# Gathering, third normalization and attention rows in one pass over the tiles

### Which function is being tuned?

```python
def _layernorm(x, axis=-1, eps=1e-05):
    m = jnp.mean(x, axis=axis, keepdims=True)
    v = jnp.var(x, axis=axis, keepdims=True)
    return (x - m) / jnp.sqrt(v + eps)

def _L0_ffn_ref(x, ...):
    ...
    sel = jnp.take_along_axis(y_tok, top_idx[:, :, None], axis=1)
    out = (weights[:, :, None] * sel).sum(axis=1)
    return out.reshape(B, S, D)

def _L1_gnn_ref(x, W, a_src, a_dst, bias, edge_index):
    ...
    h = x @ W.T
    alpha_s = h @ a_src
    alpha_d = h @ a_dst
    e = jax.nn.leaky_relu(alpha_s[src] + alpha_d[dst], negative_slope=0.2)
    m = jax.ops.segment_max(e, dst, num_segments=N)
    p = jnp.exp(e - m[dst])
    s = jax.ops.segment_sum(p, dst, num_segments=N)
    alpha = p / s[dst]
    out = jax.ops.segment_sum(h[src] * alpha[:, None], dst, num_segments=N)
    out = jax.nn.relu(out + bias)
    return x + out

x = x + _L0_gnn_ref(_layernorm(x), ...)
x = x + _L0_ffn_ref(_layernorm(x)[None], ...)[0]
x = x + _L1_gnn_ref(_layernorm(x), W, a_src, a_dst, bias, edge_index)
x = x + _L1_ffn_ref(_layernorm(x)[None], ...)[0]
```

### Which lines change?

Three pieces of work become one function, `combine_rows`, in one phase whose loops over the tiles are written out. GpSimd reads the positions straight from `m.slot`, without copies by VectorE. For each tile VectorE adds the two answers, takes statistics and, one tile later, makes the scale and the offset; ScalarE takes the root (one column for each tile), writes the normalized tile, and then multiplies `m.x` by one plus the scale, which takes the place of GpSimd's addition. The products of W with the two attention vectors are computed once by VectorE and appended to W as two columns, so that the matmul of 258 columns gives the scalars too; VectorE's copies and reductions of the rows go. ScalarE copies the product from PSUM to `m.acc`, and SyncE stores the table's rows from there. `m.weight` and `m.slot` are allocated for the whole kernel.

```diff
@@ -1101,163 +1101,6 @@
                 after(dve, stored[b], 16 * k)
                 nc.vector.tensor_tensor(ans[b][:, :], p_y[b][:, 0:D], tile_of(b2s, e), ALU.add).then_inc(answered, 1)
             pipelined(dve, MB, [(3, in_twos(answer), NEX - 1), (0, in_twos(weigh), NEX - 1)], 4, m.block_expert)
-
-def combine_phase(nc, m, answers, shared=None):
...
-def attention_rows(nc, m, wg, a_src, a_dst, table, normed, shared=None):
...
@@ -2117,6 +1960,140 @@
                 act.wait_ge(stored[b], 16 * ((NT + 1 - b) // 2))
 
 
+def combine_rows(nc, m, answers, wg, a_src, a_dst, table, shared=None):
+
+    BUF = 5
+    with phase(nc, shared) as a:
+        w = a.sb("h_w", [B, 2, HC])
+        a_sd = a.sb("h_asd", [B, 2, D])
+        junk = a.sb("h_junk", [B, D])
+        eps = a.sb("h_eps", [T, 1])
+        got = [[a.sb(f"h_got{b}{g}", [T, D]) for g in range(2)] for b in range(BUF)]
+        stats = a.sb("h_stats", [T, NT, 6])
+        mv = a.sb("h_mv", [T, NT, 2])
+        root = a.sb("h_root", [T, NT])
+        scale = a.sb("h_scale", [T, NT])
+        lean = a.sb("h_lean", [T, NT])
+        more = a.sb("h_more", [T, NT])
+        ln = [a.sb(f"h_ln{b}", [T, D]) for b in range(2)]
+        lnT = [a.sb(f"h_lnT{b}", [B, 2, T]) for b in range(2)]
+        p_t = [a.ps(f"h_pt{b}", [B, 512]) for b in range(2)]
+        p_h = [a.ps(f"h_ph{b}", [T, 512]) for b in range(2)]
+        w_in, ready, added, chain, stat, rooted, scaled, chain_s, normed, turned, copied, mul, kept, chain_p, stored = (
+            a.sem("h_" + s) for s in ("w", "ready", "added", "chain", "stat", "rooted", "scaled", "chain_s", "normed",
+                                      "turned", "copied", "mul", "kept", "chain_p", "stored"))
+        got_in = m.indirect_sems(BUF)
+        block = a.block()
+
+        @block.sync
+        def _(sp):
+            sp.dma_start(w[:, :, 0:D], wg.rearrange("(k p) n -> p k n", p=B)).then_inc(w_in, 16)
+            sp.dma_start(a_sd[:, 0, :], row_to_all(a_src, B)).then_inc(w_in, 16)
+            sp.dma_start(a_sd[:, 1, :], row_to_all(a_dst, B)).then_inc(w_in, 16)
+            for t in range(NT):
+                sp.wait_ge(kept, t + 1)
+                sp.dma_start(table[t * T:(t + 1) * T, :], m.acc[:, t, :]).then_inc(stored, 16)
+            sp.wait_ge(stored, 16 * NT)
+
+        @block.gpsimd
+        def _(pool):
+            for t in range(NT):
+                after(pool, added, t - BUF + 1)
+                for g in range(2):
+                    nc.gpsimd.indirect_dma_start(
+                        out=got[t % BUF][g][:, :], out_offset=None, in_=answers,
+                        in_offset=bass.IndirectOffsetOnAxis(ap=m.slot[:, t + g * NT:t + g * NT + 1].bitcast(U32), axis=0)
+                    ).then_inc(got_in[t % BUF], 16)
+
+        @block.vector
+        def _(dve):
+            nc.vector.memset(eps[:, :], EPS).then_inc(ready, 1)
+            nc.vector.memset(m.acc[:, :, D + 1:D + 2], 1.0).then_inc(ready, 1)
+            dve.wait_ge(w_in, 48)
+            for k in range(2):
+                for i in range(2):
+                    nc.vector.tensor_tensor_reduce(out=junk[:, :], in0=w[:, k, 0:D], in1=a_sd[:, i, :], scale=1.0,
+                                                   scalar=0.0, op0=ALU.mult, op1=ALU.add,
+                                                   accum_out=w[:, k, D + i:D + i + 1]).then_inc(ready, 1)
+                    dve.wait_ge(ready, 3 + 2 * k + i)
+
+            def add(t):
+                x, b = m.x[:, t, :], t % BUF
+                step = steps(dve, chain, 3 * t)
+                dve.wait_ge(got_in[b], 32 * (t // BUF + 1))
+                step(nc.vector.scalar_tensor_tensor(out=x, in0=got[b][0][:, :], scalar=m.weight[:, t:t + 1], in1=x,
+                                                    op0=ALU.mult, op1=ALU.add))
+                last = nc.vector.scalar_tensor_tensor(out=x, in0=got[b][1][:, :], scalar=m.weight[:, NT + t:NT + t + 1],
+                                                      in1=x, op0=ALU.mult, op1=ALU.add)
+                last.then_inc(added, 1)
+                dve.wait_ge(added, t + 1)
+                step(nc.vector.bn_stats(stats[:, t, :], x))
+                step(nc.vector.bn_aggr(mv[:, t, :], stats[:, t, :]))
+                dve.sem_inc(stat, 1)
+
+            def scale_up(t):
+                c = slice(t, t + 1)
+                step = steps(dve, chain_s, t)
+                dve.wait_ge(rooted, t + 1)
+                step(nc.vector.reciprocal(scale[:, c], root[:, c]))
+                nc.vector.tensor_scalar(more[:, c], scale[:, c], 1.0, None, ALU.add).then_inc(scaled, 1)
+                nc.vector.scalar_tensor_tensor(out=lean[:, c], in0=mv[:, t, 0:1], scalar=-1.0, in1=scale[:, c],
+                                               op0=ALU.mult, op1=ALU.mult).then_inc(scaled, 1)
+            in_order(NT, [(0, add), (1, scale_up)])
+            dve.wait_ge(kept, NT)
+            link = chained(dve, chain_p)
+            link(nc.vector.tensor_tensor(m.peak[:, :], m.acc[:, :, D], m.to[:, :], ALU.add))
+            link(nc.vector.scalar_tensor_tensor(out=m.peak[:, :], in0=m.peak[:, :], scalar=0.2, in1=m.peak[:, :],
+                                                op0=ALU.mult, op1=ALU.max))
+
+        @block.scalar
+        def _(act):
+            act.wait_ge(ready, 2)
+
+            def take_root(t):
+                act.wait_ge(stat, t + 1)
+                nc.scalar.activation(root[:, t:t + 1], mv[:, t, 1:2], ACT.Sqrt, bias=eps[:, :]).then_inc(rooted, 1)
+
+            def norm(t):
+                act.wait_ge(scaled, 2 * t + 2)
+                after(act, turned, t - 1)
+                nc.scalar.activation(ln[t % 2][:, :], m.x[:, t, :], ACT.Identity, bias=lean[:, t:t + 1],
+                                     scale=scale[:, t:t + 1]).then_inc(normed, 1)
+                nc.scalar.activation(m.x[:, t, :], m.x[:, t, :], ACT.Identity, bias=lean[:, t:t + 1],
+                                     scale=more[:, t:t + 1])
+
+            def copy(t):
+                act.wait_ge(turned, t + 1)
+                after(act, mul, t - 1)
+                nc.scalar.copy(lnT[t % 2][:, :, :].rearrange("p k n -> p (k n)"), p_t[t % 2][:, 0:2 * T]).then_inc(copied, 1)
+
+            def keep(t):
+                act.wait_ge(mul, t + 1)
+                nc.scalar.copy(m.to[:, t:t + 1], p_h[t % 2][:, D + 1:D + 2])
+                nc.scalar.copy(m.acc[:, t, 0:D + 1], p_h[t % 2][:, 0:D + 1]).then_inc(kept, 1)
+            in_order(NT, [(0, take_root), (1, norm), (2, keep), (1, copy)])
+
+        @block.tensor
+        def _(pe):
+            def turn(t):
+                pe.wait_ge(normed, t + 1)
+                after(pe, copied, t - 1)
+                for j in range(2):
+                    last = nc.tensor.transpose(p_t[t % 2][:, j * T:(j + 1) * T], ln[t % 2][:, j * B:(j + 1) * B],
+                                               m.ident[0:T, 0:T])
+                last.then_inc(turned, 1)
+
+            def multiply(t):
+                if t == 0:
+                    pe.wait_ge(ready, 6)
+                pe.wait_ge(copied, t + 1)
+                after(pe, kept, t - 1)
+                for j in range(2):
+                    last = nc.tensor.matmul(p_h[t % 2][:, 0:HC], lnT[t % 2][:, j, :], w[:, j, :], start=(j == 0), stop=(j == 1))
+                last.then_inc(mul, 1)
+            in_order(NT, [(0, turn), (0, multiply)])
+
+
 class Mem:
 
 
@@ -2148,6 +2125,8 @@
         m.mlp_in = a.sem("mlp_in")
         m.kept = a
         m.src_i = a.sb("src_i", [B, EC], I32)
+        m.weight = a.sb("weight", [T, 2 * NT])
+        m.slot = a.sb("slot", [T, 2 * NT], I32)
         m.dst_pos = a.sb("dst_pos", [B, EC], I32)
         m.dst_local = a.sb("dst_local", [B, EC])
         with ExitStack() as first:
@@ -2201,8 +2180,6 @@
         with ExitStack() as moe:
             c = Pool_(nc, moe)
             m.expert = c.sb("expert", [T, 2 * NT])
-            m.weight = c.sb("weight", [T, 2 * NT])
-            m.slot = c.sb("slot", [T, 2 * NT], I32)
             m.block_expert = c.sb("block_expert", [1, MB], I32)
             m.b1s = c.sb("b1s", [B, NEX * 8])
             m.w1s = c.sb("w1s", [B, NEX * 2, HID])
@@ -2226,7 +2203,6 @@
             with phase(nc) as side:
                 expert_phase(nc, m, io["tokens"], io["answers"], io["ln_g_cols"], io["b2_row"], side)
                 scatter_records(nc, m, "sd_", io["recs2"], m.dst_pos, m.dst_local, m.src_i, None, side, MIDDLE)
-            combine_phase(nc, m, io["answers"])
         m.ln = a.sb("ln2", [T, NT, D])
         m.mlp = [a.sb(name, shape) for name, shape in (
             ("f_gw", [B, 2, NX]),
@@ -2250,8 +2226,7 @@
             m.peak = c.sb("peak", [T, NT])
             m.acc = c.sb("acc2", [T, NT, HC])
             with phase(nc) as side:
-                normed = normalize(nc, m, "l2_", m.ln, side)
-                attention_rows(nc, m, io["wg"], io["L1_gnn_a_src"], io["L1_gnn_a_dst"], io["table"], normed, side)
```

(5 more changed lines are left out.)

### What did one profiled run look like?

The page is one execution under the profiler, slowest core; times in us unless marked ns, Lnnn a source line. Parts: engine busy times, 40 slices in busy tenths (PEclk is TensorE's granted clock), DMA queues, the critical chain, the costliest instruction groups (busy, mean ns, idle before and its releaser), DMA issues. The chain is left out here.

```text
span 2922.5 us, 54097 instructions
## 1 busy us (share of the span) xinstructions
PE 2127.7 (73%) x10465; PEld 1583.2 (54%) x10466; DVE 1724.5 (59%) x5747; ACT 1033.6 (35%) x3490; POOL 1889.3 (65%) x2015
## 2 busy tenths in 40 slices
PE   1016798469999999996468999970576666657797
PEld 0002233158888888742468999970355454545455
DVE  8827860057777777666412222225788887878646
ACT  0002111046666666522202333320344454544432
POOL 3767777767766666476377777747377777777320
PEclk9559555579999999998558999995779898998899
DMA  7344344445544444425531111113244444446000
GB/s 253 68 100 99 75 97 88 76 101 130 126 116 119 117 118 119 75 75 184 191 84 45 38 37 38 37 37 83 60 105 105 106 105 106 105 106 123 9 15 30
DMA packets 404049, 270.44 MB, mean 93 GB/s; under 512 B 313337, under 2 KB 352309, under 8 KB 402902
## 3 DMA queue, kind: packets, MB, share of 16 engines
q0 software_dynamic: 82816, 146.48, 19.9%
q1 hardware_dynamic: 310018, 106.04, 15.3%
q10 hardware_dynamic: 11092, 16.66, 1.9%
HBM read 198.16 MB, written 70.14 MB: 92 GB/s over the span
## 5 line engine op out<-in xcount | busy, mean ns | idle before, releaser
L1306 POOL DMA_INDIRECT sb_a_got<-scratch_table,sb_a_rec x464 | 449.0, 968 | 175.5 <-issue 129.5
L561 POOL DMA_INDIRECT sb_m_got<-scratch_b_table,sb_m_tail x440 | 416.8, 947 | 194.3 <-issue 108.1
L1859 POOL DMA_INDIRECT scratch_recs<-sb_rec,sb_ss_pos x384 | 368.7, 960 | 137.0 <-issue 121.8
L1425 PE MATMUL ps_a_po<-sb_a_got,sb_a_probT 128*125 128x258 f32 x928 | 290.3, 441 | 187.5 <-issue 108.2
L380 POOL DMA_INDIRECT scratch_recs<-sb_sd_rec,sb_sd_pos x288 | 286.7, 996 | 100.8 <-issue 86.1
L1425 PEld LDWEIGHTS ps_a_po<-sb_a_got,sb_a_probT 128*125 128x125 f32 x928 | 177.4, 213 | 239.4 <-issue 151.3
L649 PE MATMUL ps_m_seg<-sb_m_msg,sb_m_oh 128*125 128x257 f32 x880 | 286.0, 407 | 11.3 <-issue 11.0
L639 PE MATMUL ps_m_pre<-sb_w1c,sb_m_attrT 128*128 128x256 f32 x880 | 263.6, 381 | 0.4 <-ACT sb_m_ohT L613 0.4
L587 DVE TENSOR_TENSOR sb_m_msg<-ps_m_pre,sb_m_got 128x256 f32<-128x256 f32 x440 | 186.5, 424 | 98.8 <-PE ps_m_pre L641 96.0
L595 DVE TENSOR_TENSOR sb_acc<-sb_acc,ps_m_seg 125x257 f32 x440 | 186.1, 423 | 57.2 <-issue 33.4
L1051 PEld LDWEIGHTS ps_e_ph<-sb_e_tokT,sb_e_wg 128*128 128x128 f32 x1792 | 214.2, 196 | 8.2 <-ACT sb_e_tokT L1073 5.4
(11 more groups left out here) (345 smaller groups left out, 4496.2 us busy)
## 6 DMA issues: line engine op xcount, KB each, us to landing
scratch_recs<-sb_fs_blank SPq DMA_DIRECT2D x22, 660.0 KB, 9.8
sb_m_attr<-scratch_recs SPq DMA_DIRECT2D x220, 64.0 KB
sb_rec<-in_edge_attr SPq DMA_DIRECT2D x26, 512.0 KB, 5.4
scratch_gates<-sb_hg_row ACTq DMA_DIRECT2D x25, 375.0 KB
sb_g_gate<-scratch_gates SPq DMA_DIRECT2D x25, 375.0 KB
sb_w1s<-in_L_ffn_W SPq DMA_DIRECT2D x8, 1024.0 KB
sb_w2s<-in_L_ffn_W SPq DMA_DIRECT2D x8, 1024.0 KB
sb_a_got<-scratch_table,sb_a_rec POOLq DMA_INDIRECT x464, 2.8
```

The costliest lines, as they stand in the source:

```text
L561: nc.gpsimd.indirect_dma_start(out=got[b][:, :], out_offset=None, in_=b_table, in_offset=bass.IndirectOffsetOnAxis(ap=tail[b // 2][:, b % ...
L1306: nc.gpsimd.indirect_dma_start(out=got[b][:, h, :], out_offset=None, in_=table, in_offset=bass.IndirectOffsetOnAxis(ap=rec[b][:, h, 1:2].b ...
L1425: last = nc.tensor.matmul(p_o[b % 2][:, 0:HC], probT[b % 4][:, h * T:(h + 1) * T], got[b][:, h, :], start=(h == 0), stop=(h == 1))
L1859: nc.gpsimd.indirect_dma_start(out=recs, out_offset=bass.IndirectOffsetOnAxis(ap=at.bitcast(U32), axis=0), in_=rec[b][:, g, :], in_offset= ...
```

### How long did it take before?

| what | value |
|---|---|
| median of three runs | 2915.53 us (2913.25 to 2919.38) |
| the profiled execution's own time | 2924.37 us |
| its span in the profile | 2922.5 us |
| busy: TensorE, VectorE, ScalarE, GpSimd | 2127.7, 1724.5, 1033.6, 1889.3 us |
| mean granted TensorE clock | 0.838 |

### What was predicted before the run?

GpSimd's gathers bound the stage: 75.5 us, plus 4.1 landing, 7 chain and 3.2 to attention's loads, make 89.8 instead of 145.4. With perhaps 1 us for positions, 2915.5 - 56.5 = 2859 us, range 2848 to 2880.

### Did it help?

Faster: a run takes 1.8% less time than it did.

The kernel after takes 2860.98 us (median of four runs, 2858.73 to 2863.33), the kernel before 2914.39 us in the same comparison: 53.4 us less, a ratio of 0.982 (95% interval 0.9801 to 0.9839), so the gain is under 2% and clear of the noise. The profiled execution after took 2861.97 us, with a span of 2860.1 us.

What follows compares the result with a forecast made beforehand.

Steps and rivals of the forecast that it cites:

- The gathers stay as they are: While answers are gathered: the change removes none of GpSimd's 50 indirect DMAs, so their 75.5 us stay.
- Every engine fits in the 3.1 us of a tile's gathers: Second pass under the gathers: VectorE 2.3 us a tile, ScalarE 2.5, TensorE 2.5 to 3, the last fitting narrowly.
- The loop of almost 4 us a tile between ScalarE and TensorE: In the merged pass: a ScalarE-TensorE loop of almost 4 us a tile would give the range's upper end, 2880 us.
- It fits only because of the two columns: VectorE in the merged pass: its 2.3 us a tile counted two additions, statistics and three small operations, no reductions.
- The end behind the last gather: Behind the gathers stay 4.1 us of landing, 7 of the last tile's chain and 3.2 to attention's loads.
- One microsecond for the copied positions: Ahead of the first gather: it no longer waits for copied positions, perhaps 1 us less.
- Two table loads for each tile, the way to a slower time: ScalarE's root and identity needing different tables: two 1.28 us loads a tile, 6.3 us a tile, 2937 us; slower 0.02.

### Why was the prediction right?

The main cause of the 53.4 us (2914.4 to 2861.0) is overlap: normalization, turning, product and keeping of the rows, which before stood as a pass of 64 us behind the gathers, now run while GpSimd issues the gathers. With the same instructions and only the order changed back, so that all answers were added before the first root, the kernel took 2908.7 us: 47.7 us came back, and it no longer differed from the kernel before, which took 2911.2 us beside it (ratio 0.9992, 0.9975 to 1.0009).

- **The gathers stay as they are: held.** The prediction took over the 75.5 us from the first gather's start to the last one's unchanged. Their first and last starts are 75.2 us apart after, with 1.205 us each as before. That they set the pace was shown by leaving out one of each tile's two gathers, and with it the second expert's answer: 24.1 us less, 2836.9 us.
- **Every engine fits in the 3.1 us of a tile's gathers: held, but the margins were mis-sized.** VectorE was put at 2.3 us; with half the gathers it ran at 2.16 a tile. TensorE was put at 2.5 to 3; its matmuls and transposes (41.0 and 13.9 us for 25 tiles) make 2.2 on average, 2.7 for a tile at the lower clock (2.08 and 0.63) and 1.5 at the higher (1.14 and 0.38). ScalarE was put at 2.5, by two passes of about 0.4 us. Those passes take 0.599 and 0.586 us, but neighbouring instructions overlap (one of 0.60 us started at 1963.86, the next at 1964.36), and with all answers added before the first root ScalarE made a tile in 1.94 us. With half the gathers VectorE set the pace and waited for nothing, so it, and not TensorE, is next in line, at the clock that TensorE was granted there (0.84). The loop of almost 4 us a tile between ScalarE and TensorE, which the upper end of the range stood for, did not arise.
- **It fits only because of the two columns: implied by the sum, and shown.** The prediction counted VectorE without the reductions. With the reductions left on VectorE inside the one pass, the additions came every 3.6 us and the kernel took 2874.3 us, 13.4 more than with the columns. Not all of that is VectorE's own work: that was 3.35 us for a tile without a wait, and it waited 7.1 us in all for TensorE's product, at a granted clock of 0.52. The columns in the old order, without the overlap, brought 9.9 us (2901.3).
- **The end behind the last gather: the term that missed.** It was put at 4.1 us for the last gather to land, 7 for the last tile's chain through all engines and 3.2 from the last row kept to attention's first loads, 14.3 in all. Measured are 5.6 (last gather's start to the last addition), 9.1 and 3.3, 18.1 in all. The first part took 4.2 to 4.3 us in the three kernels that store the table only behind the gathers; here the stores run beside the gathers, and the DMA engines moved 119 GB/s over the gathering stretch against 80 before. That the stores delay the landing was not tested. In the second part, two tiles walk the chain: the scale of the last tile but one is made only behind the last addition (reciprocals at 2035.26 and 2035.60), and the last tile's transposes began, at 2039.38, only as its predecessor's matmuls ended. These took 2.08 us at a granted clock of 0.50 (1.2 GHz), where those of the tile ahead had taken 1.14 at 0.97 (close to 2.4 GHz); right after those TensorE was idle for 1.7 us. That reading is from the trace; an earlier scale was not tried. With this longer end the stage fell by 52.1 us (145.4 to 93.3) and not by 55.6.
- **One microsecond for the copied positions: too much.** From the start of the last expert's addition to the first gather it is 3.95 us before (1957.01 to 1960.96) and 3.54 after (1949.05 to 1952.59).
- **Two table loads for each tile, the way to a slower time: did not happen.** The stage after has one table load of 1.28 us for 25 roots and 50 scaled passes. The Trainium skill, page "ScalarE: Activation LUTs", section "Table sets: the hidden batching unit", states that cheap functions such as copy and identity are in every set; the trace agrees, with that one load.

The forecast of 2859 us was 2 us under the measured 2861. It forecast 56.5 us of gain and the medians show 53.4, with the kernel before at 2914.4 us in this comparison and at 2915.5 in the one that the forecast started from. In the two traces the stage alone fell by 52.1 us. So the time came out closer than the gain by luck, as the kernel before was 1.1 us faster in this comparison.

### What carries over to other kernels?

When a pass over tiles follows gathers that keep one engine issuing while the others wait, move the pass under the gathers, and first cost each engine for one tile against the issuer's time for it; removed work pays in such a place when it keeps an engine under that time. To see whether overlap or removed work brings a gain, run the same instructions with only the order changed: here that gave back 47.7 of 53.4 us. What stays exposed is the end. Here, with one tile of lag between the addition and the scale, two tiles walked the chain there by the trace, so the end should be counted with the lag in it.

### What did the runs show of the hardware?

A ScalarE pass over 256 columns with a scale and an offset for each partition took 0.599 us, where a plain copy of 250 columns from PSUM, where TensorE leaves its results, took 0.371. The Trainium skill, page "ScalarE: Activation LUTs", section "What ACT_TABLE_LOAD costs", gives 186 ns plus 0.833 ns a column and about 93 ns for each pointer operand; an estimate by it is 585 ns for the pass, which the trace bears out (599 and 586), and 394 ns for the copy, a little over the trace's 371. In the kernel before, a copy of 256 columns that did not read PSUM took 400 to 404 ns.

The TensorE clock mattered less than its rows suggest, as long as the gathers set the pace. In the stage after, the mean granted clock was 0.69, against 0.82 in the old second pass; why it was lower was not tested. Matmul records ran from 378 to 796 ns, and the gathers kept their pace all the same; only the end, behind the last gather, has the slow ones on its path. Where VectorE kept the rows' copies and reductions, and so waited for each product itself, the granted clock was 0.52 and these waits came to 7.1 us.
